# Gated scan: first state's step with a negated block of A, and another order of the last product and the transpositions back

## The diff under test

The split, zero-padded copies of the block leave the scan's weights (the other slices move up, and 192 columns fewer are loaded and split). A negated copy of the block, `a01n`, is made once at the scan's start, because the first state is kept negated. The first product now goes through `state_product` with `nfix` and `a01n`. For c = 1 this begins with the terms of tile 2, ahead of the others, and needs the high and low part of tile 2 there. For the last pair, chunk 0's transpositions back come after chunk 1's last product, and VectorE's additions for chunk 0 after chunk 1's last step.

```diff
+        self.a01n = sb("a01n", [P, C1])
...
-        loads += [(raw[:, A01_LOWER.start:A01_UPPER.stop], ws["A"][0:P, P:C])]
...
-A01_UPPER, A01_LOWER = slice(6 * P, 7 * P), slice(6 * P + C1, 7 * P + C1)
-A11 = slice(7 * P + C1, 8 * P + C1)
+A11 = slice(6 * P, 7 * P)
...
+            nc.scalar.activation(sh.a01n[:, :], sh.a01[:, :], ACT.Copy, scale=-1.0).then_inc(negated, 1)
             act.wait_ge(recip, 2)
...
-                        if last and (s, c) == (STEPS - 1, 0):
+                        if last and (s, c) == (STEPS - 1, 1):
                             results(0)
...
-            def state_product(c, h, l, whole, high_in, low_in, banks_read, midway=None):
+            def state_product(c, h, l, whole, from_whole, high_in, low_in, banks_read):
...
-                        mm = pe.matmul(bank[2][C1 * j:C1 * (j + 1)], sh.a01[:, :], whole[:, j, :],
+                        mm = pe.matmul(bank[2][C1 * j:C1 * (j + 1)], from_whole[:, :], whole[:, j, :],
                                        start=first, stop=not first, skip_group_check=True)
...
                     row_tiles(True)
-                    if midway:
-                        midway()
                     high_in(1)
                     column_tiles(True)
...
                 def banks_read():
-                    if s - 1 in SUMMED:
+                    if s == 1:
+                        pe.wait_ge(q["g_out"], 3 * i + 3)
+                    elif s - 1 in SUMMED:
...
-                midway = (lambda: last_back(0)) if last else None
                 if s == 1:
-                    product(c, "A", hi[c], lo[c], high_in, low_in, midway)
+                    pe.wait_ge(negated, 1)
+                    whole, from_whole = nfix[c], sh.a01n
                 else:
-                    state_product(c, hi[c], lo[c], value(c, s - 1), high_in, low_in, banks_read, midway)
+                    whole, from_whole = value(c, s - 1), sh.a01
+                state_product(c, hi[c], lo[c], whole, from_whole, high_in, low_in, banks_read)
...
             rolled(pe, NP, pair, 2, 1)
+            last_back(0)
             last_back(1)
```

More of the change, by code:

```diff
@@ L244 @@
 W00, W10 = ({w: slice(2 * P * n + P * k, 2 * P * n + P * (k + 1)) for n, w in enumerate("UGA")} for k in range(2))
-A01_UPPER, A01_LOWER = slice(6 * P, 7 * P), slice(6 * P + C1, 7 * P + C1)
-A11 = slice(7 * P + C1, 8 * P + C1)
-UG01 = [slice(8 * P + C1 * (k + 1), 9 * P + C1 * (k + 1)) for k in range(2)]
-UG11 = [slice((9 + k) * P + 2 * C1, (10 + k) * P + 2 * C1) for k in range(2)]
+A11 = slice(6 * P, 7 * P)
+UG01 = [slice(7 * P + C1 * k, 8 * P + C1 * k) for k in range(2)]
+UG11 = [slice((8 + k) * P + C1, (9 + k) * P + C1) for k in range(2)]
 SCAN_W = UG11[1].stop
@@ L883, in _ @@
             if loads:
-                nc.gpsimd.memset(sh.raw[:, A01_UPPER.start:A11.stop], 0.0).then_inc(zeroed, 1)
+                nc.gpsimd.memset(sh.raw[:, A11.start:A11.stop], 0.0).then_inc(zeroed, 1)
                 nc.gpsimd.memset(sh.raw[:, UG11[0].start:UG11[1].stop], 0.0).then_inc(zeroed, 1)
@@ L1188, in gated_scan @@
         turned_back, x_done, normed_first = sem("turned_back"), sem("x_done"), sem("normed_first")
+        negated = sem("negated")
         names = ("mm", "u_out", "g_out", "fixed", "mult", "h_done", "h_hi", "h_lo", "first_lo")
@@ L1586, in product @@
                 every, lower, upper = slice(0, P), slice(0, C1), slice(C1, P)
[L1588 to L1595, removed]
+                half = 0 if w == "U" else 1
+                from_last = (every, UG11[half])
+                from_first = {half: [UG01[half]], 1 - half: []}
                 third = False
-                for j in order:
+                for j in range(3):
                     high_in(j)
@@ L1654, in advance @@
                 q = Q[c]
-                last = isinstance(i, int) and (i, c, s) == (NP - 1, 1, STEPS - 1)
                 def low_in(j):
```

## The program it belongs to

```python
xn = _ln(x, norm1_scale, norm1_bias)
u = jnp.einsum('bhwc,cd->bhwd', xn, Wu) + bu
g = jax.nn.sigmoid(jnp.einsum('bhwc,cd->bhwd', xn, Wg) + bg)

def step(h, _):
    h = g * jnp.einsum('bhwc,cd->bhwd', h, A) + (1.0 - g) * u
    return (h, None)
h_last, _ = jax.lax.scan(step, jnp.zeros_like(u), None, length=T)   # T = 8
x = x + h_last
xn2 = _ln(x, norm2_scale, norm2_bias)
m = jax.nn.gelu(jnp.einsum('bhwc,cf->bhwf', xn2, mlp_w1) + mlp_b1)
m = jnp.einsum('bhwf,fc->bhwc', m, mlp_w2) + mlp_b2
return x + m
```

## Baseline

| what | value |
|---|---|
| time, median of 3 runs | 1134.36 us (1134.22 to 1138.07) |
| profiled execution | span 1134.6 us |
| TensorE (PE) busy | 1046.9 us, 92% |
| VectorE (DVE) busy | 821.9 us, 72% |
| ScalarE (ACT) busy | 719.1 us, 63% |
| GpSimd (POOL) busy | 345.5 us, 30% |
| mean granted TensorE clock | 0.973 of full |
| scan, in the profile's timeline | from about 534.5 to 887.2 us |

### Profiler output for the unedited kernel

The page is one execution under the profiler, slowest core; times in us unless marked ns, Lnnn a source line. Parts: engine busy times, 40 slices in busy tenths (PEclk is TensorE's granted clock), DMA queues, the critical chain, the costliest instruction groups (busy, mean ns, idle before and its releaser), DMA issues. The chain is left out here.

```text
span 1134.6 us, 26019 instructions
## 1 busy us (share of the span) xinstructions
PE 1046.9 (92%) x9298; PEld 827.3 (73%) x9298; DVE 821.9 (72%) x2102; ACT 719.1 (63%) x1325; POOL 345.5 (30%) x365
## 2 busy tenths in 40 slices
PE   4579999996999999998899999999998899999998
PEld 2278888882888888887555755655655688889997
DVE  7555546545788878888597699699698776666665
ACT  4556556646667776666766666665644567666665
POOL 2060111212322222332267167166267111111110
PEclk9879999998899999999999999999998899999999
DMA  9688899957600000001000000000000011011111
GB/s 295 218 171 175 160 168 194 167 120 175 137 0 0 0 0 0 0 0 28 22 1 1 1 1 1 1 1 1 1 1 1 1 28 28 22 23 24 28 28 42
DMA packets 141386, 64.24 MB, mean 57 GB/s; under 512 B 116992, under 2 KB 136096, under 8 KB 141296
## 3 DMA queue, kind: packets, MB, share of 16 engines
q1 hardware_dynamic: 134344, 38.31, 17.6%
q0 software_dynamic: 4096, 11.39, 4.0%
q10 hardware_dynamic: 2864, 13.40, 3.3%
HBM read 44.21 MB, written 12.58 MB: 50 GB/s over the span
## 5 line engine op out<-in xcount | busy, mean ns | idle before, releaser
L1133 PE MATMUL L_conv_ps<-w2hl,L_conv_hhi 128*128 128x384 f32 x768 | 225.6, 362 | 0.0
L941 ACT ACTIVATE L_conv_hf<-L_conv_ps,L_conv_b 128x512 f32<-128x512 f32 x192 | 131.9, 687 | 138.3 <-PE L_conv_ps L1114 136.2
L1133 PE MATMUL L_conv_ps<-w2hl,L_conv_hlo 128*128 128x192 f32 x768 | 188.1, 252 | 0.0
L895 POOL TENSOR_TENSOR X<-X,L_conv_b 128x192 f32 (+1 forms) x128 | 74.0, 609 | 361.1 <-DVE L_conv_hlo L1015 331.5
L1250 POOL TENSOR_TENSOR sc_lo<-XS,sc_hi 128x512 fp32r<-128x512 f32 x96 | 142.4, 1498 | 112.5 <-ACT sc_hi L1326 112.5
L1015 DVE TENSOR_TENSOR L_conv_hlo<-L_conv_hf,L_conv_hhi 128x512 fp32r<-128x512 f32 x192 | 129.8, 691 | 57.2 <-ACT L_conv_hhi L950 56.0
L1133 PEld LDWEIGHTS L_conv_ps<-w2hl,L_conv_hlo 128*128 128x128 f32 x768 | 146.3, 191 | 0.1
L1133 PEld LDWEIGHTS L_conv_ps<-w2hl,L_conv_hhi 128*128 128x128 f32 x768 | 144.4, 188 | 0.1
L1326 ACT ACTIVATE sc_hi<-XS 128x512 fp32r<-128x512 f32 x144 | 87.4, 629 | 80.0 <-DVE XS L1391 27.5
L662 PE MATMUL psF<-spectrum,X 100*24 100x64 f32 x4352 | 128.4, 290 | 6.9 <-issue 3.9
L662 PEld LDWEIGHTS psF<-spectrum,X 100*24 100x24 f32 x4352 | 121.3, 121 | 16.5 <-issue 16.0
(11 more groups left out here) (157 smaller groups left out, 2156.8 us busy)
## 6 DMA issues: line engine op xcount, KB each, us to landing
X<-in_L_conv_w SPq DMA_DIRECT2D x136, 144.0 KB
rows_spectrum<-XS ACTq DMA_DIRECT2D x8, 768.0 KB, 4.8
d<-rows_spectrum ACTq DMA_DIRECT2D x8, 768.0 KB, 5.4
X<-in_x SPq DMA_DIRECT2D x32, 192.0 KB, 4.3
out<-X SPq DMA_DIRECT2D x60, 96.0 KB, 2.3
XS<-d POOLq DMA_DIRECT2D x48, 96.0 KB, 4.6
XS<-in_x POOLq DMA_DIRECT2D x4, 768.0 KB, 9.2
X<-in_x POOLq DMA_DIRECT2D x4, 768.0 KB, 15.7
```

What stands on the lines that cost most here:

```text
L895: nc.gpsimd.tensor_tensor(X[:, GT * i + k, :], X[:, GT * i + k, :], b2[:, :], ALU.add).then_inc(biased if XS is None else based, 1)
L941: nc.scalar.activation(hf[:, m % 3, :], ps[:, RB + m % 2, :], gelu, bias=b1[:, m:m + 1]).then_inc(act1, 1)
L1133: mm = pe.matmul(o, x, w, start=(m == 0 and n == 0), stop=(m == MT - 1 and n == 1), skip_group_check=True)
```

## Measured

About level: a run takes 0.22% less time than it did.

Twenty runs of each kernel gave 1135.12 us (1131.92 to 1137.96) after the change and 1137.65 us (1134.22 to 1142.18) before it. The ratio is 0.9978, with a 95% interval of 0.9969 to 0.9988: 2.5 us faster, between 1.4 and 3.5. The kernel before was slower over twenty runs than over the three of the table ahead of the prediction (1134.36 us), so the gain is taken from the ratio of the two sets of twenty.

What follows compares the result with a forecast made beforehand. The prediction took VectorE to bound the first steps and a chain through VectorE the scan's end. From 1134.36 us it took 3.7 us at the end and 0.3 in the first steps: 1130.4 us, range 1127.3 to 1133.2.

Steps and rivals of the forecast that it cites:

- The end of the scan: Scan's end, a chain through VectorE: its 3.64 us idle goes, the end comes near 883.5 instead of 887.2, gaining 3.7 us.
- VectorE's last step: Chunk 1's last state at the scan's end: 4.1 us, plus about 0.9 us for the elementwise pass beside GpSimd's weight splits.
- The additions: VectorE's adding back for both chunks at the scan's end: 2.54 and 2.20 us, after its last step.
- The first step: First state's eight steps: TensorE saves about 0.35 us each, 2.8 in all, mostly turned into waiting for VectorE; 0.3 us gained.
- The feared loss: First state's eight steps: TensorE might wait 0.7 us each for a low part, losing 5.6 us, giving 1136 us.
- 1134.36 - 3.7 - 0.3: Whole kernel: time before, less 3.7 us at the scan's end and 0.3 us in the first steps, giving 1130.4 us.
- the added ScalarE pass for the negated block: Scan's start: one small ScalarE pass making the negated block, claimed to be off the chain.

## Afterwards

### Why the prediction was wrong

The measured gain of 2.5 us has one main cause and one cost. The new order of TensorE's and VectorE's work at the scan's end took 3.4 us off in the profiles, and the narrower weights put 1.3 us back at the scan's start. The new order alone made the kernel 4.9 us faster (3.3 to 6.5), of which its profile accounts for 3.4. The other half of the change alone made it 1.6 us slower (0.3 to 3.0). With both, and the weights cut at 768 columns instead of 672, it was 4.0 us faster (2.5 to 5.4).

**The end of the scan: right in mechanism and near in size.** The prediction said that VectorE's 3.64 us of idle time would go, because TensorE had done chunk 0's transpositions back before completing chunk 1's last product, and it counted 3.7 us. The profiles show 3.44 (19.93 us down to 16.49). Two terms under it were off, in opposite directions. VectorE's last step was to take 5.0 us and took 5.8: one addition of two SBUF operands waited for GpSimd's last weight split and took 2.39 us. The additions were to take 4.74 us and took 4.32, as they ran in one piece. Part of the 3.44 us is tied to the clock: between 873.8 and 880.9 the kernel before had a granted clock of 0.62 of full speed, after TensorE's waits for VectorE's last state, and the rest of chunk 1's product took 4.79 us there (876.14 to 880.93). In the kernel after, the same part ran with no such wait ahead of it, at a granted clock of 1.00, and took 3.38 (871.25 to 874.63). The prediction had no term for this; it was inside the 3.64 us of idle time that it took away whole. In two other profiled kernels with the old order the scan's end took 19.42 us instead of 19.93, which puts the gain between 2.9 and 3.5 us.

**The first step: right that TensorE's saving would be swallowed; of the 0.3 us counted nothing shows.** The prediction held that VectorE sets the pace there, busy 9.79 us of 10, and that little of 2.8 us saved on TensorE would show. Its 2.8 us were 0.35 a step, where its own two figures, 1.39 and 1.08, differ by 0.31. In the profiles TensorE was busy 286.5 to 286.6 us between 567 and 867 us in the three kernels with the new first step and 288.2 to 288.3 in the three with the old, some 1.7 us less. From the scan's first TensorE piece to VectorE's last state, the stretch with all eight first steps, the kernel took 333.09 us before and 333.01 after; the six profiled kernels lie between 333.01 and 333.33 with no order by the form of the first step, so a gain, if there is one, is hidden in 0.3 us of scatter. The feared loss, TensorE standing for a low part of the first state, did not show either: its waits for GpSimd's low parts rose only from 6.6 to 7.8 us between 566 and 867 us, and the stretch did not become longer.

**The step that failed: "1134.36 - 3.7 - 0.3", a sum with no term for the narrower weights.** Of the scan's start the prediction named only the added ScalarE pass for the negated block, as off the chain. That held: the pass took 0.24 us, began at 538.68, after the scan's first piece at 536.77, and so has no part in the longer handover. It put the removal of 192 weight columns at nothing, without a reason. The pieces that GpSimd subtracts shrank from 768 to 672 columns, the first one ended 0.2 us sooner after its start, and a VectorE copy of eight columns, which had slipped through at the boundary between the two in 0.21 us, now began just behind it and lasted until GpSimd's second piece was done: 1.50 us. All of the MLP's last statistics stood behind the copy, and the scan waits for them. Nothing in the kernel before had arranged the short copy; it had been luck. Cutting at 768 columns again brought 0.21 us back; cutting the kernel before at 672 columns, with its work unchanged, made it 1.91 us. This is shown by six traces that agree: 0.20 or 0.21 us with a first piece of 768 columns, 1.50 or 1.91 with 672, and TensorE's idle time ahead of the scan 2.96 us in the first case and 4.25 or 4.67 in the second.

With that term the gain comes to 3.44 + 0.08 - 1.29 = 2.2 us, inside the measured 1.4 to 3.5; the 0.08 us are the difference of 333.09 and 333.01, which is no more than scatter.

The Trainium skill, page "SBUF — State Buffer", section "SBUF: two separate sides", says that the port pair which VectorE and GpSimd share is locked for a whole instruction, "an exclusive lock, not a bandwidth split". Under "Who interferes with whom" it lists `tensor_scalar` among the instructions that can take the pair when their operands meet certain conditions, and `tensor_tensor` with both inputs in SBUF as contending with GpSimd's reads. By that rule a VectorE instruction caught by a GpSimd one waits until that one is done. The traces agree: the copy ended at 531.45 beside GpSimd's 531.42, and the addition, which takes 0.69 us when free, at 879.05 beside 878.51. No run here shows in which mode the copy ran.

**The time itself.** 1135.12 us lies above the range's 1133.2, and mostly for another reason: the starting point, which the sum took as exact. The kernel before measured 1134.36 us in three runs and 1137.65 in twenty. Applied to 1134.36 us, the measured ratio gives 1131.9 us, inside the range; from 1137.65 us, even the forecast gain of 4.0 us gives 1133.7, outside it. The range had nothing for the scatter of a median of three.

### What to carry to other kernels

When a change makes a piece of side work smaller, look at what starts near its end: an instruction of another engine that slipped between two pieces may then be caught by the second. Where VectorE must do something small and urgent beside GpSimd, cut GpSimd's work so that a boundary falls there, or run it elsewhere; here that was worth 1.3 us for one number. A saving on TensorE counts only where TensorE ends last; here it counted for nothing that could be seen, in a stretch in which TensorE was busy 9.77 us of 10.

### What the runs showed of the hardware

- A VectorE `tensor_scalar` on 128x8 float32 in SBUF, 0.17 us when free, took 1.50 (in two traces) and 1.91 us when it began just after a GpSimd subtraction of 672 or 864 columns had, and ended within 0.03 us of that one's end. The statistics instructions beside it were not held: four aggregations took 0.38 us, as they did at 533.60, without GpSimd.
- The same instruction, begun in the last 0.2 us of one GpSimd subtraction, got in ahead of the next, though the two follow each other without a gap (0.20 to 0.21 us in three traces).
- A VectorE addition of two SBUF operands began at 876.66 beside a GpSimd subtraction from 875.44 to 878.51 and ended at 879.05: 2.39 us instead of 0.69. The multiplications between them, with one PSUM operand, were not held: all 168 of the scan took 0.66 to 0.69.
- TensorE, after waits of 1.88 and 1.89 us for VectorE, worked from 873.8 to 880.9 at a granted clock of 0.62 of full speed, between its two levels of 1.2 and 2.4 GHz. Its four full-precision records took 1.98 us together there and 1.08 in the kernel after, at 1.00.
